# Nineteen rounds of a cross-attention stage, with and without a loop around twelve of them

**Profiler page.** How to read it: one execution, slowest core, us unless ns; L and a number is a source line. 1 busy time by engine, 2 the same in 40 slices (tenths; PEclk the granted TensorE clock), 3 DMA queues, 4 the chain that set the end, 5 groups by cost and what they waited for, 6 DMA issues and landing times.

```text
span 1222.9 us, 30858 instructions
## 1 busy us (share of the span) xinstructions
PE 1104.8 (90%) x12262; PEld 770.9 (63%) x12262; DVE 716.5 (59%) x1732; ACT 572.3 (47%) x1028; POOL 445.2 (36%) x392
## 2 busy tenths in 40 slices
PE   4979899989989999799978888879999999789997
PEld 2646777767767777566645666546666666555654
DVE  5445566656656665247625666633555555488785
ACT  2443566556646555433314544526666666412211
POOL 5579999999999920111000000001111111000000
PEclk8959999999999999899979999989999999999998
DMA  7421221222122000300000000001000000000000
GB/s 188 141 83 50 94 83 57 76 97 83 48 83 83 20 8 2 112 1 1 1 1 2 2 0 0 1 1 40 26 25 25 25 25 13 1 1 0 23 19 19
DMA packets 23740, 47.66 MB, mean 39 GB/s; under 512 B 8311, under 2 KB 15412, under 8 KB 21092
## 3 DMA queue, kind: packets, MB, share of 16 engines
q1 hardware_dynamic: 20612, 25.19, 7.0%
q0 software_dynamic: 3040, 21.17, 4.7%
HBM read 44.51 MB, written 1.84 MB: 38 GB/s over the span
## 4 chain that ended last, share of the span: by engine, by line
PE 63%; issue 16%; DVE 16%; ACT 3%; POOL 1%; DMA 1%; SPq 0%; POOLq 0%; DVEq 0%; ACTq 0%
PE PS L563 6%; PE PS L556 5%; PE PO L580 4%; PE PS L1262 4%; PE PT L594 4%; PE PO L1275 3%; PE PT L1297 3%; DVE prob L1212 3%; PE PT L1089 3%; PE PO L1316 3%; PE PT L612 2%; PE PO L1310 2%; PE PS L1533 2%; PE PO L586 2%; PE PO L1134 2%
## 5 line engine op out<-in xcount | busy, mean ns | idle before, releaser
L794 DVE TENSOR_REDUCE prob<-PS 112x2 f32<-112x224 f32 (+1 forms) x256 | 158.5, 662 | 109.9 <-PE PS L563 94.2
L717 ACT ACTIVATE big<-PS 125x896 f32<-125x896 f32 x128 | 117.6, 918 | 128.6 <-PE PS L563 128.6
L556 PE MATMUL PS<-big,qm 32*112 32x487 f32 x512 | 141.8, 629 | 24.5 <-DVE prob L794 15.2
L228 POOL TENSOR_TENSOR tick_g<-tick_g 1x1 f32<-1x1 f32 x50 | 9.2, 185 | 384.3 <-PE PO L1122 132.6
L563 PE MATMUL PS<-qm,big 32*125 32x112 f32 (+1 forms) x2048 | 141.8, 277 | 0.4 <-issue 0.4
L563 PEld LDWEIGHTS PS<-qm,big 32*125 32x125 f32 (+1 forms) x2048 | 119.1, 181 | 1.8 <-issue 1.5
L1374 ACT ACTIVATE big<-PS 125x1792 f32<-125x1792 f32 x48 | 79.6, 1658 | 32.5 <-PE PS L1262 32.5
L1468 POOL TENSOR_TENSOR qm<-qT,pmask 128x224 f32<-128x224 f32 x32 | 17.9, 559 | 204.2 <-DVE qT L1451 204.2
L556 PEld LDWEIGHTS PS<-big,qm 32*112 32x112 f32 x512 | 36.4, 174 | 65.4 <-issue 43.8
L1691 POOL TENSOR_TENSOR m_raw<-f_up,f_down 128x1024 f32<-128x1024 f32 x20 | 59.3, 3014 | 5.7 <-DVE PO L323 5.6
L1691 POOL TENSOR_TENSOR m_raw<-m_raw,f_coef 128x1024 f32<-128x1024 f32 x20 | 60.2, 3011 | 0.0
(11 more groups left out here) (293 smaller groups left out, 2573.9 us busy)
## 6 DMA issues: line engine op xcount, KB each, us to landing
ctxT<-in_ctx SPq DMA_DIRECT2D x32, 375.0 KB, 3.1
f_down<-in_L_ffn_up_weights POOLq DMA_DIRECT2D x5, 1024.0 KB, 5.3
f_coef<-in_L_ffn_up_weights POOLq DMA_DIRECT2D x5, 1024.0 KB, 6.2
f_down<-in_L_ffn_down_weights POOLq DMA_DIRECT2D x5, 1024.0 KB, 5.0
f_coef<-in_L_ffn_down_weights POOLq DMA_DIRECT2D x5, 1024.0 KB, 4.8
f_up<-in_L_ffn_W_exp SPq DMA_DIRECT2D x1, 1024.0 KB, 7.2
f_turned<-in_L_ffn_W_con SPq DMA_DIRECT2D x1, 1024.0 KB, 5.8
X<-in_x SPq DMA_DIRECT2D x2, 448.0 KB, 4.4
```

Of the source, the lines that this page charges most:

```text
L556: last = pe.matmul(PS[0:T, g, 0:T + TC], q[rows, m, e, :], k[rows, m, e, :], start=True, stop=True)
L717: act.activation(prob2[:, e, g:g + 2, :, :].rearrange("p r c q -> p r (c q)"), PS[0:KT, g:g + 2, 0:NB2 * T], ACT.Exp).then_inc(s("x_probs" ...
L794: last = v.tensor_reduce(nm2[:, m, e, g:g + 2, 16 * (1 - e) + part], PS[0:T, g:g + 2, lo:hi], AX.X, ALU.max, negate=True)
```

**Timings so far.**

| | us |
|---|---|
| median of 3 runs (lowest, highest) | 1222.83 (1222.51, 1230.88) |
| the profiled execution | 1224.68 |
| its span | 1222.9 |
| TensorE busy in the span | 1104.8 (90%) |
| TensorE busy in 155 to 255 us (first pass of the loop) | 95.70 of 100 |
| TensorE busy in 255 to 355 us (second pass) | 94.67 of 100 |
| TensorE busy in 355 to 455 us (third pass) | 91.79 of 100 |
| GpSimd busy in the same three | 97.68, 97.74, 77.42 |

**Task.**

```python
qkv, qkv_a = x @ Wqkv + bqkv, xa @ Wqkv_aux + bqkv_aux      # x (16,112,256), xa (16,375,256)
q, k, v = split heads of qkv;  _, ka, va = split heads of qkv_a   # 16 heads of 16
h_main = softmax(q @ k.T / 4) @ v
h_aux  = softmax(q @ ka.T / 4) @ va
out = h_main * (1 - sigmoid(g)) + h_aux * sigmoid(g)
return out @ Wo + bo
# layer 0: x += attn(ln(x)); x += xattn(ln(x), ctx); x += ffn(ln(x))
# layer 1: the same order with another attention, cross attention and feed-forward
```

**Patch.** The helper that drives the stage calls its body 19 times with plain numbers, and the loop is gone. GpSimd does not use this helper. In the written-out rounds every address and every semaphore threshold is a constant; the body and the order of its instructions stay as they are.

```diff
         def rounds2(engine, body, after_first=None):
 
 
-            for r in range(-1, 3):
+            for r in range(-1, B + 2):
                 body(r, r % 4)
                 if r < 0 and after_first:
                     after_first()
-            with engine.Fori(0, (B - 4) // 4, 1) as c:
-                for i in range(3, 7):
-                    body(c * 4 + i, i % 4)
-            for r in range(B - 1, B + 2):
-                body(r, r % 4)
```

**Forecast.** TensorE was taken to bound the stage. Its two jumps back, 5.6 + 1.5 = 7.1 us, taken from 1222.8 gave 1215.7, forecast as 1216 us, range 1211 to 1221.5 us.

**After the run.**

| | before | after |
|---|---|---|
| median us (lowest, highest), 14 runs each | 1223.54 (1214.49, 1232.19) | 1216.62 (1207.87, 1220.54) |
| span of the profiled execution | 1222.9 | 1215.0 |
| TensorE, end of round 2 to end of round 14 | 304.81 (457.99 - 153.18) | 298.76 (450.94 - 152.18) |

A forecast was written before the change was run, and what follows sets the result against it.

The forecast's parts named there:

- Only what TensorE loses to the loop can come back: In the looped stage, TensorE was said to be the bound, busy 95.70 of the loop's first 100 us.
- The two jumps cost 1.5 and 5.6 us, 7.1 in all: TensorE's two jumps back: first 1.65 us stop less 0.18 entry, second round 30.49 us long; all on the path.
- The second stop leaves the matmuls slower: Behind TensorE's second jump back, the same pair of matmuls takes 1.15 us, against 0.66 us behind the first.
- Inside a pass the loop costs nothing: Register arithmetic is hidden behind matmuls: written-out round 24.90 us, first looped one 24.94; constants there save next to nothing.
- Other ways: Less gain if fetches come late or the 4.16 us stop is unusually large; ScalarE and VectorE answering sooner, near zero.
- Straight code met no late fetch: Strongest slower way: twelve straight rounds stop about 4 us at four places beside 1 MB loads, about 1232 us.
- GpSimd still had slack: GpSimd, busier than TensorE by the table, was said to hold nothing up in the loop's first 100 us.

**Why the prediction was right.**

**The main cause.** TensorE's two jumps back over a body of four rounds took 3.43 and 5.88 us, because the body was fetched from memory again in each pass; the change removes them, at 0.14 us a round for the written-out code. Three runs show it on the twelve rounds that were looped. With only TensorE written out they took 299.4 us; with only TensorE looped, 304.3; before they took 304.8 and after 298.8. With all engines looped over two rounds in place of four, five jumps back took about 0.21 us each, and the twelve rounds 298.1 us, though every register computation was still there. In 300 us of that run the instruction queue moved 6 packets, all ahead of the first jump, against 37 before and 34 after. In each of the six dear jumps of three kernels exactly one packet moved, and the branch ended 1.3 to 1.4 us behind it. The Trainium skill, page "Runtime: NRT & Kernel Launch", section "Instruction fetch mechanics", says that TensorE's instruction buffer holds 2048 instructions, and that a taken branch whose target is outside the current window of two pages, 256 instructions each, has to wait for a fetch. The packet in each dear jump agrees, and so do the 2048: four rounds are about 2790 matmuls and weight loads (1395 and 1393 in 155 to 255 us), two rounds half of that. The window of two pages does not: two rounds are more than 512 instructions, and their jumps fetched nothing.

**Only what TensorE loses to the loop can come back.** Right. ScalarE and VectorE jumped back in 45 and 63 ns, and writing out these two alone left the twelve rounds at 304.3 us.

**The two jumps cost 1.5 and 5.6 us, 7.1 in all.** The right rows, and nearly the right size. Against ordinary looped rounds of 24.75 us, the twelve rounds before had 304.8 - 297.0 = 7.8 us too much: 1.6 for the first jump (26.40 - 24.76), 5.7 for the second (30.49 - 24.76), 0.2 for the entry and 0.2 in the last looped round, where TensorE stood still for 0.23 us with no releaser; the last 0.1 is rounding. The second jump is the dearer one by 2.5 us of stop and 1.6 us of slow clock. Its instruction packet started only as a load of 1 MB ended, 3.6 us behind the start of the branch in place of 1.1; with that load cut to 32 KB the jump took 3.94 us in place of 5.88.

**The second stop leaves the matmuls slower.** Right, and it is the clock. Stretches of the trace before; behind the times stand busy time (and count) of TensorE, its weight loads, VectorE, ScalarE and GpSimd, then the granted clock, the DMA share and GB/s:

```profile
355.80:359.60 3.80, 0.00 (x0) 0.00 (x0) 0.83 (x6) 0.05 (x1) 3.74 (x4) 1.00 0.11 43
359.60:363.00 3.40, 3.38 (x52) 2.90 (x52) 1.24 (x2) 0.92 (x1) 3.40 (x2) 0.51 0.02 5
363.00:367.00 4.00, 4.00 (x46) 2.87 (x40) 1.53 (x4) 2.81 (x7) 4.00 (x3) 0.99 0.00 0
```

TensorE stood still for 3.8 us with the clock at 1.00. Then it ran at 0.51, the lower level of 1.2 GHz, for 3.4 us, and came back to 2.4 GHz. Of the 5.7 us of this jump 4.2 are the stop, and the rest, 1.6, goes to the slow clock. After the change the granted clock is 1.00 all through 153 to 455 us.

**Inside a pass the loop costs nothing.** This step failed. It compared one written-out round (24.90 us) with the first looped one (24.94 us), and that one carries 0.18 us of the loop's entry. The next looped rounds take 24.76 and 24.75 us. So the loop was not free but ahead, and the change gives back 12 x 0.14 = 1.7 us that the sum lacked: 7.8 - 1.7 = 6.1, the 6.05 us measured, where 7.1 was forecast. The two errors, 0.7 too little for the stops and 1.7 left out, partly cancel. The difference sits at one wait, 0.20 us longer in the rounds shown here. VectorE's reduction before the seventh unit, and TensorE's start on it, in the traces before and after:

```profile
196.88 1.24 DVE L794 TENSOR_REDUCE prob<-PS 112x2 f32<-112x224 f32 x2 [0.72 <-PE PS L563]
...
198.18 0.66 PE L556 MATMUL PS<-big,qm 32*112 32x487 f32 x2 [0.90 <-DVE prob L794]
```
```profile
195.79 1.24 DVE L789 TENSOR_REDUCE prob<-PS 112x2 f32<-112x224 f32 x2 [0.72 <-PE PS L558]
...
197.28 0.66 PE L551 MATMUL PS<-big,qm 32*112 32x487 f32 x2 [1.10 <-DVE prob L789]
```

Looped, TensorE starts 0.06 us after the reduction ends (196.88 + 1.24 = 198.12), written out 0.25 us after (197.03). With TensorE alone written out the wait was 1.09 us and the round 24.89; with all engines looped over two rounds 0.89 and 24.75. So it follows the form of TensorE's code. Why the written-out form answers later was not found.

**Other ways.** Straight code met no late fetch: TensorE has no idle time without a releaser in the 300 us after the change, though GpSimd's loads of 1 MB ran beside it. GpSimd still had slack: it now waits 15.25 us near the end of the stage, where it waited 21.52 us. That the forecast of 1216 us met 1216.6 within a microsecond is luck. It set out from 1222.8 us, the median of three runs, where fourteen gave 1223.5; and the medians moved by 6.9 us, of which the twelve rounds gave 6.05. From the twelve rounds alone it would have come out at 1217.5. What gave the other 0.9 us is not shown; it is small beside the scatter of single runs, 1214.49 to 1232.19 us before.

**What to carry to other kernels.**

Before writing a hardware loop out, read the duration of the branch on its line, engine by engine: here a body that was still buffered was jumped back over in 0.2 us and needed no change, and one that was not cost 3.4 to 5.9 us a branch. If one jump is dearer than the others, look for a large load that moves when its instruction packet is due. A shorter body may do as well as no loop: here a loop over two rounds took 298.1 us where the written-out program took 298.8. And compare like rounds, not the first of a loop, before calling the loop's inner cost zero.

**What the runs showed of the hardware that was not expected.**

A stop of TensorE does not by its length alone decide whether the clock falls. In the run with TensorE alone looped the stops of 1.98 and 1.99 us were both followed by the lower level (0.53 behind the first); in the run with one weight load cut to 32 KB a stop of 2.22 us was not. Stretches of the first and of the second:

```profile
256.00:257.40 1.40, 0.52 (x12) 0.53 (x14) 0.05 (x1) 0.00 (x0) 1.40 (x1) 1.00 0.04 12
257.40:261.00 3.60, 3.60 (x53) 2.95 (x47) 1.24 (x2) 1.46 (x2) 3.60 (x2) 0.53 0.00 0
```
```profile
355.40:357.60 2.20, 0.04 (x4) 0.05 (x4) 1.02 (x6) 0.33 (x1) 2.14 (x3) 1.00 0.00 0
357.60:361.00 3.40, 3.40 (x68) 3.00 (x72) 1.24 (x2) 1.67 (x3) 3.40 (x3) 1.00 0.02 5
```

From the context keys at the end of a round to the next ones TensorE takes 6.79 us in a round without a jump. The jump with the short stop of 1.98 us made that 10.25 us, 3.5 more; the jump with the longer stop of 2.22 us made it 8.93, only 2.1 more. Which of the two a stop brings could not be told from its length.

Also unexpected was that register operands cost TensorE nothing that shows: looped rounds, with their arithmetic for addresses and thresholds, were the shorter ones, 24.75 against 24.90 us.
